# Group-norm attention: all score products in two row groups, values in bursts of four blocks

**Profiler page.** How to read it: one execution, slowest core, us unless ns; L and a number is a source line. 1 busy time by engine, 2 the same in 40 slices (tenths; PEclk the granted TensorE clock), 3 DMA queues, 4 the chain that set the end, 5 groups by cost and what they waited for, 6 DMA issues and landing times.

```text
span 188.7 us, 4783 instructions; the slowest of 8 cores (186.0 to 188.7 us)
## 1 busy us (share of the span) xinstructions
PE 170.4 (90%) x1808; PEld 92.9 (49%) x1808; DVE 141.1 (75%) x351; ACT 129.7 (69%) x214; POOL 113.3 (60%) x116
## 2 busy tenths in 40 slices
PE   0048999799899899999999999999999999999992
PEld 0047443365266455555556555555555555545550
DVE  2469596576587867788979698999899889854354
ACT  2029574484777879696969789889999998763210
POOL 6000027998255547575657597887898898798000
PEclk9999999799999999999999999999999999999999
DMA  5894003434101230022020110100110000000025
GB/s 162 233 304 136 0 0 83 131 78 117 38 3 40 47 105 3 14 50 68 0 66 0 25 44 0 40 30 2 25 41 3 0 5 0 4 2 3 0 111 222
DMA packets 9351, 10.55 MB, mean 56 GB/s; under 512 B 3824, under 2 KB 5744, under 8 KB 9328
## 3 DMA queue, kind: packets, MB, share of 16 engines
q1 hardware_dynamic: 9328, 10.25, 18.9%
HBM read 3.93 MB, written 1.57 MB: 29 GB/s over the span
## 4 chain that ended last, share of the span: by engine, by line
PE 74%; SPq 2%; DVE 1%; DMA 1%; issue 1%; ACT 0%; DVEq 0%
PE score_ps L535 16%; PE score_ps L529 14%; PE o_ps L551 14%; PE o_ps L407 6%; PE o_ps L553 6%; PE o_ps L396 4%; PE sm_ps L513 3%; PE score_ps L396 3%; PE score_ps L581 3%; PE o_ps L581 1%; DMA qx<-max_neg 1%; PE score_ps L592 1%; PE o_ps L496 1%; SPq L350 1%; SPq L351 1%
## 5 line engine op out<-in xcount | busy, mean ns | idle before, releaser
L1045 POOL TENSOR_TENSOR p_lo<-p_f 128x512 f16<-128x512 f32 x64 | 85.6, 1339 | 35.0 <-ACT p_f L679 34.1
L679 ACT ACTIVATE p_f<-score_ps 128x1024 f32<-128x1024 f32 x64 | 65.4, 1021 | 3.9 <-PE score_ps L535 3.9
L834 DVE CUSTOM_DVE_ANT_0 pair_max<-sm_ps,excess 128x512 bf16<-128x512 f32 x64 | 44.2, 690 | 14.7 <-ACT excess L702 13.9
L702 ACT ACTIVATE excess<-sm_ps 128x512 f32<-128x512 f32 x64 | 38.3, 598 | 14.4 <-PE sm_ps L513 12.5
L848 DVE TENSOR_TENSOR p_lo<-p_f 128x512 f16<-128x512 f32 x64 | 46.2, 725 | 1.3 <-ACT p_f L679 1.3
L551 PE MATMUL o_ps<-v_sb,p_f 128*128 128x97 f16 x512 | 44.4, 205 | 0.0
L551 PEld LDWEIGHTS o_ps<-v_sb,p_f 128*128 128x128 bf16 x512 | 37.3, 97 | 13.7 <-issue 10.7
L553 PE MATMUL o_ps<-v_sb,p_lo 128*128 128x49 f16 x512 | 42.7, 185 | 0.0
L535 PE MATMUL score_ps<-qk,kx 48*128 48x512 f16 x128 | 38.7, 381 | 0.0
L529 PE MATMUL score_ps<-qx,kx 112*128 112x512 f16 x128 | 37.9, 377 | 0.5 <-DMA qx<-max_neg 0.5
L553 PEld LDWEIGHTS o_ps<-v_sb,p_lo 128*128 128x128 f16 x512 | 37.1, 96 | 0.8
(11 more groups left out here) (134 smaller groups left out, 252.0 us busy)
## 6 DMA issues: line engine op xcount, KB each, us to landing
p_f<-w_qkv_t SPq DMA_DIRECT2D x3, 576.0 KB, 9.8
x_res<-x SPq DMA_DIRECT2D x6, 256.0 KB, 5.4
out<-x_res SPq DMA_DIRECT2D x6, 256.0 KB, 2.1
qx<-qk SPq DMA_DIRECT2D x12, 96.0 KB, 2.2
kx<-qk SPq DMA_DIRECT2D x12, 96.0 KB, 2.3
wp_st<-w_proj_t SPq DMA_DIRECT2D x1, 576.0 KB, 11.3
qk<-qk SPq DMA_DIRECT2D x6, 96.0 KB, 2.3
qk<-k_diff SPq DMA_DIRECT2D x6, 48.0 KB, 2.1
```

What stands on the lines that cost most here:

```text
L679: nc.scalar.activation(p_f[:, r:r + 2, :].rearrange("p r n -> p (r n)"), score_all[:, b * HALF:(b + 2) * HALF], ACT.Exp, scale=SCALE)\
L702: nc.scalar.activation(excess[:, k % 2, :], sm_ps[0][:], ACT.Relu).then_inc(excess_ready, 1)
L834: nc.vector.tensor_tensor_reduce(pair_max[:, k % 2, :], sm_ps[1][:], excess[:, k % 2, :], 1.0, LEAST, ALU.add, ALU.max, max_row[:, n % 2, ...
L1045: nc.gpsimd.tensor_tensor(p_lo[:, r, :], p_f[:, r, :], p_hi[:, r, :], ALU.subtract).then_inc(plo_pool, 1)
```

**Old kernel.**

| | us |
|---|---|
| median of 2 runs | 192.81 (190.92 and 194.69) |
| profiled execution | 190.37 |
| its span on the slowest core (3), first to last instruction | 188.7 |
| spans of the other cores | 186.0 to 186.9 |
| busy on core 3: TensorE / VectorE / ScalarE / GpSimd | 170.4 / 141.1 / 129.7 / 113.3 |

**Computes.**

```
h = gn(x)                                  # 32 groups, eps 1e-5
q, k, v = h.T @ w_qkv.T                    # (N, 3C), split in three
attn = softmax(q @ k.T * D**-0.5)          # 8 heads, 1024 x 1024
out = x + (attn @ v) @ w_proj.T + b_proj
```

**Modification.**

1. Every score product is 48 or 49 rows high. Each head has its operands twice in memory, in rows 0 to 48 and in rows 64 to 112 (`qh`, `kh`, `ql`, `kl`, in a ring of 6 heads). An even block uses the lower copy, an odd one the upper. A block is now three products (`open_scores`, `key_lows`, `query_lows`), and the two blocks of a period alternate product by product, so that neighbours lie in different row groups of 64.
2. Maxima: the first product of tile k (rows 0 to 47) stands beside the second product of tile k-1 (rows 64 to 111). `block_max` moves to the next period.
3. Values are made for four blocks in every second period. Maxima stand behind the scores in the periods that end in values, ahead of them in the others, so that scores of two periods follow each other.
4. A `qk` unit moves from slot 54 to slot 2, the others and the `v` and `turn` units mostly to slots that are multiples of 4. `sums` stays ahead of `block_max` only before slot 96.
5. DMAs: 9 a piece instead of 7, two for each row instead of one. GpSimd fills six whole `kh` tiles at the start instead of 16 strips.

```diff
-    LAG = 6
+    BURST = 4
+    LAG = BURST + 2
+    SLOWEST = NT + LAG - BURST
...
-    QK_ORDER = [t for j in range(CT) for t in (j, CT + j)]
+    QK_ORDER = [0, CT, 1, 2, CT + 1, CT + 2]
...
-    AUX += [(s, "v", i) for i, s in enumerate((4, 6, 8, 10, 12, 18, 20, 22, 24, 32, 40, 48, 56, 62, 64, 70))]
-    AUX += [(s, "qk", QK_BEFORE + i) for i, s in enumerate((-2, 0, 14, 16, 30, 38, 46, 54))]
+    AUX += [(s, "v", i) for i, s in enumerate((4, 6, 8, 10, 12, 16, 20, 24, 28, 36, 44, 52, 60, 64, 68, 72))]
+    AUX += [(s, "qk", QK_BEFORE + i) for i, s in enumerate((-2, 0, 2, 32, 14, 16, 40, 48))]
...
-    TURN_PERIODS = (39, 43, 63, 64)
+    TURN_SLOTS = (80, 88, 124, 132)
...
-        g -= LAG + NT - 2 + 2 * delay
+        g -= SLOWEST + 2 * delay
...
+                for copy in (0, UP):
+                    for tile, p0, n, r in head_pieces(u, 0):
+                        for part, heads in enumerate((qh, ql)):
+                            sp.dma_start(heads[u % HEAD_RING][copy + r:copy + r + n, :], qk[p0:p0 + n, part, tile, :]).then_inc(asm_done[u], 16)
...
+                for copy in (0, UP):
+                    sp.dma_start(qh[u % HEAD_RING][copy + D:copy + D + 1, tokens(half)].rearrange("a (p t) -> a p t", t=QT), max_neg[:, n % 2, :])\
+                        .then_inc(row_done, 16)
...
-                if c >= RING:
-                    pe.wait_ge(sm_free if second else excess_ready, c // 2)
+                if k > 0:
+                    pe.wait_ge(sm_free if second else excess_ready, k)
...
+            def score_operands(g):
+                u, i = divmod(g, HS)
+                half, mt = divmod(i, NT)
+                copy = g % 2 * UP
+                return u % HEAD_RING, slice(copy, copy + D), slice(copy, copy + D + 1), slice(mt * P, mt * P + P), tokens(half)
...
+                burst_behind = s % BURST == (FIRST + LAG) % BURST
+                if not burst_behind:
+                    if 0 <= s < STEPS:
+                        maxima(s // 2, 0)
+                    if 0 < s <= STEPS:
+                        maxima(s // 2 - 1, 1)
                 if g >= 0:
+                    open_scores(g + 1)
                     open_scores(g)
-                    open_scores(g + 1)
...
+                    key_lows(g + 1)
+                    key_lows(g)
+                    query_lows(g + 1)
+                    query_lows(g)
+                if burst_behind:
+                    if 0 <= s < STEPS:
+                        maxima(s // 2, 0)
+                    if 0 < s <= STEPS:
+                        maxima(s // 2 - 1, 1)
...
-                if g >= LAG:
-                    for f in (g - LAG, g + 1 - LAG):
+                if g >= LAG and g % BURST == LAG % BURST:
+                    for f in range(g - LAG, g - LAG + BURST):
                         values(f)
```

More of the change, by code:

```diff
@@ L101, in groupnorm_attention_kernel @@
         else:
-            BANK_OF.append(("o", ((slot // 2 - FIRST_VALUES) // 4 + 1) % 2 if slot >= 2 * FIRST_VALUES else int(slot > FIRST or kind != "qk")))
+            BANK_OF.append(("o", ((slot // 2 - FIRST_VALUES) // 4 + 1) % 2 if slot >= 2 * FIRST_VALUES else int(slot > FIRST and kind == "qk")))
     def halves_before(n):
@@ L148, in head_pieces @@
         return got
-    def upper_pieces(u, first_tile):
-        return [(tile, p0, n, UP + r) for tile, p0, n, r in head_pieces(u, first_tile)]
-    HEAD_DMAS = [sum((3 + first_tile // CT) * len(head_pieces(u, first_tile)) for first_tile in (0, CT)) for u in range(HEADS)]
+    HEAD_DMAS = [sum((4 + first_tile // CT) * len(head_pieces(u, first_tile)) for first_tile in (0, CT)) for u in range(HEADS)]
     ctx = ExitStack()
@@ L346, in assemble_k @@
+                head_is_free(u)
+                sp.wait_ge(const_done, CONSTS)
                 sp.wait_ge(aux_free, AUX_NUMBER["qk", unit] + 1)
+                for copy in (0, UP):
+                    for tile, p0, n, r in head_pieces(u, CT):
+                        for part, heads in enumerate((kh, kl)):
+                            sp.dma_start(heads[u % HEAD_RING][copy + r:copy + r + n, :], qk[p0:p0 + n, part, tile, :]).then_inc(asm_done[u], 16)
                 sp.wait_ge(kdiff_ready, max(t for t, *_ in head_pieces(u, 0)) + 1)
+                if u >= DIFF_RING:
+                    sp.wait_ge(sm_full, NT * (u - DIFF_RING + 1))
@@ L497, in aux, with maxima @@
                 mm.then_inc(aux_full, 1)
-            def max_chunk(c):
-                u, i = divmod(c, HS)
-                nt, second = divmod(i, 2)
-                if i == 0:
+            def maxima(k, second):
+                u, nt = divmod(k, NT)
+                if nt == 0 and not second:
                     if u == 0:
@@ L621, in _ @@
                             first_shares(*SHARE_AFTER[f])
-            for g in range(STEPS - LAG, STEPS):
+            for g in range(STEPS - BURST, STEPS):
                 values(g)
@@ L956, in _ @@
                 half = half_done(g, 1)
-                if half is not None:
-                    sums(half)
-                if 0 <= s < STEPS:
-                    block_max(s // 2)
-                    if s % NT == NT - 2:
-                        half_maxima(s // NT)
-                if half is not None:
+                sums_first = s < SUMS_FIRST
+                if half is not None and sums_first:
+                    sums(half)
+                if 0 < s <= STEPS:
+                    block_max(s // 2 - 1)
+                    if s % NT == 0:
+                        half_maxima(s // NT - 1)
+                if half is not None:
+                    if not sums_first:
+                        sums(half)
                     normalise(half)
```

119 lines of the change are left out of this document (55 added, 64 removed).

**Estimate beforehand.** The prediction took TensorE to set the pace, by its own work and two shape changes a period. Terms -2.7 - 1.9 - 1.0 - 1.2 - 1.3 + 0.5 + 1.0 = -6.6 took 190.37 to 183.8 us, range 179 to 190.

**Effect.** Run time went down by 2.0%.

| | before | after |
|---|---|---|
| median of the comparison | 190.69 us (10 runs) | 186.77 us (11 runs) |
| profiled execution | 190.37 | 186.77 |
| span on core 3 / core 4 | 188.7 / 186.9 | 185.1 / 182.8 |
| busy on core 3: TensorE / VectorE / ScalarE / GpSimd | 170.4 / 141.1 / 129.7 / 113.3 | 165.8 / 145.8 / 131.1 / 100.0 |

The ratio is 0.980, 95% interval 0.975 to 0.986: 2.0% faster, surely faster than no change, though not surely by 2%. The forecast was 183.8 with a range of 179 to 190. So the range held, the likeliest case did not: 3.6 us of the 6.6 came in the profiled execution. Where the other 3.0 went is the question of what follows.

What follows compares the result with a forecast made beforehand.

Steps and rivals of the forecast that it cites:

- (a): Slots 18 to 70: two TensorE shape changes per two periods instead of four, 0.10 less a period, -2.7 us.
- R3: Rival: weight loads for four pairs in a row do not hide; 208 us, chance 0.05; mild form 189 to 191, 0.06.
- R4: Rival: two blocks' products, accumulating in neighbouring banks, run one after another; about 225 us, chance 0.03.
- (b): Slots 72 to 126: low parts of VectorE and GpSimd meet, GpSimd bounds at 1.62 a period; -1.9 us with turns.
- R1: Rival: low parts of VectorE and GpSimd evade each other, TensorE bounds throughout; 179.8 us, chance 0.22.
- R2: Rival: VectorE, held up behind GpSimd, makes block_max late and maxima wait, 1.73 a late period; 190.5 us, chance 0.14.
- (c): Slots 128 to 140, without maxima: TensorE's period shortens, GpSimd needs more; -1.0 us, ends 0 and 2.2.
- the gain of the clock: Core 3's clock fall after the slot 4 waits should go on most cores: 1.3 us gained, ends 0 and 1.7.
- (e): SP's queue: more copies ahead of the first row, split in two DMAs, delay slot 14, +0.5 us; later rows nothing.
- (d): Before the scores: TensorE's waits for ScalarE and VectorE go, -1.2 us; the clock fall goes on most cores, -1.3.
- (f): First burst of a half: v or turn units wait for the previous half's normalise, +1.0 us, ends 0 and 2.

Runs made afterwards that it cites:

- values_each: Changed kernel with values of two blocks made in every period again, row groups kept without the bursts: 192.04 us, ratio 1.016.
- half_both: Changed kernel with the low parts of both VectorE and GpSimd on 256 of 512 columns, the rest zero: 182.79 us, ratio 0.959.
- merged: Changed kernel with one DMA bringing high and low part of a piece, side by side in one buffer: 184.25 us, ratio 0.968.
- experiment 10: Also called row_late: changed kernel with the first row's DMAs behind the copies of head 2's queries on SP's queue: 193.50 us, ratio 1.012.
- merged_norm: Against merged, VectorE's normalise moved behind the period's low part: 187.68 us, ratio 0.986.
- plow_first: Changed kernel with VectorE's low part ahead of block_max in each period: 197.55 us, ratio 1.043.
- norm_spread: Against merged, halves 8 to 11 normalised two periods after their sums: 184.26 us, ratio 0.972.

**Why the prediction missed its likeliest value, point by point.**

- **(a) Shape changes.** Right: -2.7 forecast, -2.4 measured in slots 14 to 74, pairs and gaps as drawn. The visible waits of TensorE there were 1.2 before (0.59 for a row at 61.77, 0.58 for VectorE at 49.82) and 0.9 after, so 0.3 of the 2.4 may be theirs. values_each shows that the halved number of changes gives the rest. "No other engine is near" holds as long as each cycle has a unit in it: the one cycle of slots 18 to 70 that has none now, from slot 54 to 58, took 3.49 and not 3.08. R3 and R4 are dead by the rows of the result.
- **(b) The late loop.** The step that failed. It said that the low parts meet and GpSimd is the bound at 1.62, and gave -1.9 with the turns. That they meet is right, the size is wrong: -0.3 measured, 1.66 a period in the mean of 3.07 and 3.57. What it left out is who pays. GpSimd's share of the price fell and VectorE's rose, and VectorE is occupied for 6.58 of 6.71 us, which the busy share over the whole span (141.1 of 188.7, quoted in R1 as room to pay) hid. VectorE's own sum for four periods was never made, though ScalarE's was. By lengths it is 4 x (0.68 + 0.68) + 0.8 + 0.17 = 6.4. From start to start it is about 5.9, since each instruction begins some 0.07 before the one ahead has ended, and so under TensorE's 6.15. The holds beside GpSimd add 0.9 (0.31 on `max_neg`, 0.08 and twice 0.24 on low parts), and 6.7 is what was measured. R2 named this mechanism (VectorE held up, `block_max` late, the second maxima product waiting) and gave it 0.14; it overrated its price at 1.73. The rule of the Trainium skill that was weighed there (GPSIMD Engine Reference, Key points: GpSimd contends with VectorE instructions that have two SBUF inputs) would have put the sum near 186. For (b), which gained next to nothing, the trace agrees with it better than with my 1.62: half_both, where both low parts are short, is the only kernel whose cycles without a turn all reach 3.07 from slot 94 on. For (c), which gained 0.9, it does not, and that the total came out near 186 is partly luck, as that sum still had the gain of the clock in it.
- **(c) Slots 128 to 140.** -1.0 forecast for seven periods, -0.9 measured for the six up to the scores of slot 140. But a wait of 0.51 for a row's DMA stands in it at slot 134, see (e).
- **(d) Waits of slot 4.** -1.2 forecast. Both waits are gone, one of 0.44 for `max_row` is new at 36.16 us: -0.8.
- **(d) The clock.** -1.3 forecast, 0 measured: core 3 shows 0.991 as in the earlier trace rows, now at 44 to 50 us. The forecast took the gap of slot 4 for the whole cause. It is gone, and the fall now comes behind the wait that (e) added, a few us further on. merged, which removes that too, shows no fall; that a wait so short is the cause is not shown (experiment 10).
- **(e) SP's queue.** +0.5 forecast, +0.6 measured for the first row. "Later rows: nothing" was wrong: the queue is busy without a break from 27.5 to 65 us, the second row leaves at 51.87 with its maxima ready at 49.2, and the row of the last half, whose `block_max` now stands a period later, holds up slot 134 by 0.51.
- **(f) Units in the first burst.** +1.0 forecast, and no wait of theirs for `normalise` in the profile after: 0. merged_norm shows that the mechanism is there, 0.7 us away (3.7 us in six waits).
- Not forecast as such: -0.3 at the end, in part the seventh period of (c).

On core 4: -2.4 - 0.3 - 0.9 - 0.8 + 0.6 - 0.3 = -4.1, the measured difference of the spans (186.9 to 182.8). Core 3, the slowest in both, gained 3.6. The other rule weighed (TensorE: Matmul & The Clock Gate, What overlaps and what doesn't, in the Trainium skill) says that a load overlaps only a product of another row group. Here both groups were busy in every pair, and six pairs in a row kept 0.21 to 0.22: the trace disagrees in this place too.

Which version is best: merged, 184.3 us, ratio 0.968 and 0.972 in two calls. Its ten counted executions took 183.7 to 184.9, the changed kernel's thirteen 185.0 to 187.7. half_both marks what is left in the late loop, 2.4 us from slot 74 to 126 (44.18 in merged, 41.78 there); none of the three rearrangements of VectorE's work that were tried (plow_first, merged_norm, norm_spread) won any of it in the total.

**What to carry to other kernels.**

Before a change takes TensorE's slack away, add up every other engine's work for one cycle in the stretch where it counts, with exclusions charged to each of the two engines in turn; the busy share of the span hides an engine that is full in the late loop. Count DMA issues in the queue ahead of the one that starts a stage, since each cost 0.6 us here whatever its size, and merge them before reordering them. Idle time of TensorE is paid twice when the granted clock falls after it, as with the 5.2 us of row_late, and on eight cores it is enough that one of them does.

**What the runs showed of the hardware that was not expected.**

- One DMA issue on SP's queue takes 0.59 us for 32 KB as for 96 KB, 0.63 with the gap behind it. One DMA that carries high and low part of a piece costs little more, 0.67 to 0.75 with the gap (in merged three in 2.01 us and eight in 6.04).
- A low part of 256 columns on VectorE takes 0.41 us alone and 0.63 to 0.70 beside a low part of GpSimd, one of 512 columns 0.68 and 0.92; `max_neg`, four columns wide, 0.17 and 0.48. `block_max`, which reads PSUM, stays at 0.66 to 0.69 beside GpSimd.
- Of two products in different row groups the second may start 0.23 late (132.79 and 133.02) and then costs a full step, 0.22: a pair is a pair only when both are released together.
